# Two graph attention layers: the products of q on DVE instead of POOL

**Profiler page.** How to read it: one execution, slowest core, us unless ns; L and a number is a source line. 1 busy time by engine, 2 the same in 40 slices (tenths; PEclk the granted TensorE clock), 3 DMA queues, 4 the chain that set the end, 5 groups by cost and what they waited for, 6 DMA issues and landing times.

```text
span 546.7 us, 20019 instructions; the slowest of 8 cores (539.5 to 546.7 us)
## 1 busy us (share of the span) xinstructions
PE 469.7 (86%) x8982; PEld 425.2 (78%) x8982; DVE 438.2 (80%) x764; ACT 367.1 (67%) x496; POOL 269.4 (49%) x337
## 2 busy tenths in 40 slices
PE   2896898999998959799998998899989997878770
PEld 2785796887987959698987987798979886868770
DVE  0237569754888579998897999897998999999995
ACT  3235565574655398799883778799865877988604
POOL 0006449333176153866342895755426959674313
PEclk9998688888886669899998999799999997988895
DMA  7999011202005000000000000000000002110003
GB/s 221 303 309 318 34 42 40 79 2 78 2 9 149 2 3 2 2 3 4 2 3 3 2 3 2 2 2 2 3 3 2 2 4 79 41 41 2 3 4 153
DMA packets 11157, 26.84 MB, mean 49 GB/s; under 512 B 1216, under 2 KB 3392, under 8 KB 10944
## 3 DMA queue, kind: packets, MB, share of 16 engines
q1 hardware_dynamic: 9968, 24.45, 13.9%
q10 hardware_dynamic: 1104, 1.12, 0.7%
HBM read 21.37 MB, written 4.19 MB: 47 GB/s over the span
## 4 chain that ended last, share of the span: by engine, by line
DVE 42%; PE 36%; ACT 8%; issue 6%; POOL 4%; DMA 3%; ACTq 0%; POOLq 0%
PE acc L960 15%; DVE neg L724 9%; PE wide L996 8%; DVE pos L731 7%; ACT neg L472 5%; PE misc L983 5%; DVE sums L747 4%; DVE o L772 4%; DMA weight<-in_W 3%; DVE xs L803 3%; DVE total L757 3%; DVE y_parts L737 2%; POOL y L392 2%; DVE xs L786 2%; PE acc L996 1%
## 5 line engine op out<-in xcount | busy, mean ns | idle before, releaser
L472 ACT ACTIVATE neg<-s_ps,sd 128x1024 fp8e4<-128x1024 f32 x253 | 267.2, 1121 | 58.8 <-PE s_ps L933 58.8
L960 PE MATMUL acc<-y_parts,pos 128*128 128x65 f16 x4096 | 186.4, 199 | 26.1 <-DVE pos L731 21.1
L960 PEld LDWEIGHTS acc<-y_parts,pos 128*128 128x128 fp8e4 x4096 | 165.4, 102 | 46.7 <-DVE pos L731 23.5
L960 PE MATMUL acc<-y_parts,neg 128*128 128x65 f16 x4096 | 182.5, 199 | 0.0
L960 PEld LDWEIGHTS acc<-y_parts,neg 128*128 128x128 fp8e4 x4096 | 157.4, 101 | 0.0
L392 POOL TENSOR_TENSOR y<-h_ones,uvpq 128x260 f32<-128x260 f32 x128 | 119.3, 956 | 76.0 <-DVE y_parts L737 55.7
L724 DVE SCALAR_TENSOR_TENSOR neg<-neg,mask 128x512 int32<-128x512 int32 x128 | 95.9, 749 | 24.1 <-ACT neg L472 23.4
L731 DVE TENSOR_TENSOR pos<-neg,mask 128x512 int32<-128x512 int32 x128 | 110.0, 859 | 2.9
L400 POOL TENSOR_TENSOR y_parts<-y,y_parts 128x260 f16<-128x260 f32 x64 | 56.7, 906 | 74.5 <-ACT y_parts L480 74.5
L747 DVE TENSOR_TENSOR sums<-acc,uvpq 128x390 f32<-128x390 f32 (+1 forms) x97 | 49.0, 505 | 35.7 <-PE acc L960 35.4
L429 POOL TENSOR_TENSOR h_sum<-h_sum,h_ones 128x256 f32<-128x256 f32 x48 | 46.1, 980 | 2.2 <-POOL h_sum L429 2.0
(11 more groups left out here) (116 smaller groups left out, 447.8 us busy)
## 6 DMA issues: line engine op xcount, KB each, us to landing
adj_rows<-in_adjT SPq DMA_DIRECT2D x16, 512.0 KB, 9.4
xs<-in_x SPq DMA_DIRECT2D x8, 512.0 KB, 9.3
out_x<-xs SPq DMA_DIRECT2D x8, 512.0 KB, 2.8
xT<-in_xT SPq DMA_DIRECT2D x4, 512.0 KB, 12.6
xs<-in_xT SPq DMA_DIRECT2D x4, 512.0 KB, 16.2
weight<-in_W SPq DMA_DIRECT2D x3, 512.0 KB, 18.8
adj_rows<-in_W1T SPq DMA_DIRECT2D x1, 1024.0 KB, 6.8
neg<-in_W0T SPq DMA_DIRECT2D x1, 512.0 KB, 6.1
```

The lines of the kernel that those rows point to most:

```text
L472: nc.scalar.activation(neg[G % 2][:, t, :], s_ps[:, :], ACT.Sign, bias=sd[graph(u)][:, t, H + h:H + h + 1], saturate=False).then_inc(signe ...
L960: last = nc.tensor.matmul(acc[bank % ACCS][:, at:at + KD], edge[:, t, cols], y_parts[G % 2][:, k, t, part], start=(t == 0 and part == 0), ...
```

**Timings so far.**

- time, median of 3 runs: 547.43 us (546.93 to 547.62)
- the profiled execution: 548.8 us, span of its slowest core 546.7 us
- spans of the cores: 539.5 to 546.7 us
- PE (matmul) busy: 469.7 us, 86%
- DVE busy: 438.2 us, 80%, 764 instructions
- ACT busy: 367.1 us, 67%, 496 instructions
- POOL busy: 269.4 us, 49%, 337 instructions
- mean granted TensorE clock, slowest core: 0.887 of full

**Task.**

```python
x = x + GAT(x, adj; W_proj, W_att, b_att)      # GAT has a relu at its end in layer 0
x = layernorm(x)
x = layernorm(x + GAT(x, adj; W, a1, a2))

def GAT(x, adj):                                # 16 graphs of 1024 nodes, 512 features, 8 heads of 64
    xp = einsum('bnd,do->bno', x, W)            # h: the projected nodes, per head
    s = xh . a_src ; d = xh . a_dst             # a source and a target score of each node and head
    scores = leaky_relu(s_i + d_j + b, 0.2)
    scores = where(adj_ij > 0, scores, -1e30)   # about 1 of 64 pairs is an edge
    att = softmax_j(scores)
    return einsum('bhij,bhjk->bhik', att, xh)
```

**Modification.** POOL's `scale_head` makes only the product of v, as before in two instructions of 260 elements a partition. The product of q becomes one instruction of 520 elements on DVE (`scale_q`), in slot 1 of each head, for the head after it, ahead of that slot's edges; it has a semaphore of its own (`scaled_q`), on which ACT's rounding of q waits. DVE makes the low part of q itself, so its product follows that in the same queue.

```diff
--- before.py
+++ after.py
@@ -233,7 +233,9 @@
         normed = sem("normed")
 
         bounds = sem("bounds")
+        bounds_col = sem("bounds_col")
         scaled = sem("scaled")
+        scaled_q = sem("scaled_q")
         lo_v = sem("lo_v")
         weighted = sem("weighted")
         combined = sem("combined")
@@ -374,7 +376,6 @@
                 nc.gpsimd.tensor_copy(h_ones[q][:, :, :, K].rearrange("p t h -> p (t h)"),
                                       bound[q][:, 0:1].to_broadcast([P, T * H])).then_inc(bounds_col, 1)
 
-            bounds_col = sem("bounds_col")
             def scale_head(G):
 
                 u, h = divmod(G, H)
@@ -385,12 +386,11 @@
                     pool.wait_ge(bounds_col, u + 1)
                 if h == HEADS_HALF:
                     pool.wait_ge(high_copied, T * (u + 1))
-                for k, split in ((0, lo_v), (1, lo_q)):
-                    wait(pool, split, G)
-                    for tiles in TILE_HALVES:
-                        factor = uvpq[q][:, 2 + k, tiles, h:h + 1].to_broadcast([P, T // 2, KD])
-                        product = nc.gpsimd.tensor_tensor(y[:, k, tiles], h_ones[q][:, tiles, h, :], factor, ALU.mult)
-                    product.then_inc(scaled, 1)
+                wait(pool, lo_v, G)
+                for tiles in TILE_HALVES:
+                    factor = uvpq[q][:, 2, tiles, h:h + 1].to_broadcast([P, T // 2, KD])
+                    product = nc.gpsimd.tensor_tensor(y[:, 0, tiles], h_ones[q][:, tiles, h, :], factor, ALU.mult)
+                product.then_inc(scaled, 1)
 
             def low_part_v(G):
 
@@ -474,7 +474,7 @@
 
             def high_part(G, k):
 
-                act.wait_ge(scaled, 2 * G + k + 1)
+                act.wait_ge(scaled_q if k else scaled, G + 1)
                 if k == 0:
                     wait(act, attended, T * (G - 1))
                 nc.scalar.activation(y_parts[G % 2][:, k, :, 0, :], y[:, k], ACT.Copy).then_inc(rounded, 1)
@@ -730,6 +730,20 @@
                 dve.wait_ge(neg_made, NCHUNK * G + c + 1)
                 nc.vector.tensor_tensor(p32, n32, m32, ALU.bitwise_xor).then_inc(edges, 1)
 
+            def scale_q(G):
+
+                u, h = divmod(G, H)
+                q = graph(u)
+                if h == 0:
+                    dve.wait_ge(factors, u + 1)
+                    dve.wait_ge(low_copied, T * (u + 1))
+                    dve.wait_ge(bounds_col, u + 1)
+                if h == HEADS_HALF:
+                    dve.wait_ge(high_copied, T * (u + 1))
+                wait(dve, lo_q, G)
+                factor = uvpq[q][:, 3, :, h:h + 1].to_broadcast([P, T, KD])
+                nc.vector.tensor_tensor(y[:, 1], h_ones[q][:, :, h, :], factor, ALU.mult).then_inc(scaled_q, 1)
+
             def low_part_q(G):
 
                 yp = y_parts[G % 2]
@@ -858,6 +872,7 @@
             guard_top(0)
             guard_c(0)
             scale_factors(0)
+            scale_q(0)
             for c in range(NCHUNK):
                 if c < V_SIGNS:
                     sign_tile_v(T - V_SIGNS + c)
@@ -866,6 +881,7 @@
                     low_part_q(0)
                 pos_edges(0, c)
 
+            SCALE_Q_AT = 1
             EDGES_AT = {1: 0, 3: 1, 4: 2, 6: 3}
             for u in range(UNITS):
                 prep, ends = u + 1 < UNITS, u > 0
@@ -877,6 +893,8 @@
                         s = T * h + it
                         if G > 0 and it == 0:
                             weights(G - 1, slice(0, T), 3 * (G - 1))
+                        if ahead and it == SCALE_Q_AT:
+                            scale_q(G + 1)
                         if ahead and it in EDGES_AT:
                             neg_edges(G + 1, EDGES_AT[it])
                         if ahead and it == 4:
```

**Effect.** Slower: a run takes 0.88% more time than it did.

The changed kernel takes 553.70 us (median of 20 runs) against 547.02 us of the kernel before in as many. The ratio leaves out runs in which one die ran slower than the other at a lower granted clock, or which lay more than 1.5% above the fastest of their kernel, while the two medians hold all runs. It is 1.0088, 95% interval 1.0054 to 1.0123, which is +4.8 us on 547.4 us: slower, by 0.9%. A second, later comparison gave 1.0107 (1.0035 to 1.0180).

A forecast was written before the change was run, and what follows sets the result against it. The prediction took DVE to bound unit 3, and TensorE and DVE to alternate before; +2.7 us and +3.8 us less 5 us gave +1.5 us, so 549.0 us, 8 times in 10 between 541.5 and 555.5 us.

The forecast's parts named there:

- What bounds the kernel: DVE bounds unit 3, busy 120.56 of 131.00 us; in units 0 to 2 the limit alternates between TensorE and DVE.
- The price of the product: On DVE, 32 products of 520 elements at 0.78 us each add 25 us.
- The relief from POOL: About 61 us less POOL work, which stretches DVE's instructions, gives DVE back 13 us.
- Its rival: Each removed POOL product returns 0.36 us to DVE, repaying 23 of 25 us: 544.4 us; over 0.2% faster had chance 0.36.
- net load: On DVE, added products less the relief from POOL come to 12 us, 0.38 us per head.
- Which instructions POOL stretches: POOL stretches DVE's work; pos edges take 0.66 us with POOL idle, up to 1.17 us beside a POOL instruction.
- The share on the path: Seven products in unit 3 cost +2.7 us; about 40% of 25 in units 0 to 2 cost +3.8 us.
- The credit of 5 us for shorter waits: ACT's 6.0 us wait for POOL's y and part of DVE's 23.4 us for ACT's signs shrink: -5 us.
- The sum: Over the whole kernel, path costs less the credit for shorter waits give +1.5 us.

**Why the prediction missed a part.**

The direction was right (slower), and the time lay inside the range, but the shift was forecast as +1.6 us and is +4.8 us. Point by point:

- **What bounds the kernel.** Said: DVE bounds unit 3, DVE and TensorE take turns in the rest. It held. DVE is 86.84 us busy in the 89.4 us of heads 23 to 30, seven heads of unit 3. With one more product a head on DVE, which nobody waits for, it is 4.4 us busier there, and the stretch is 4.4 us longer. Outside this unit only a part of such work is paid (see the share below).
- **The price of the product.** Said: 32 x 0.78 = 25 us. It measured 25.8 us, 807 ns each.
- **The relief from POOL.** Said: 13 us. This term was mis-sized. It is 19.3 us: DVE's other groups fell from 438.2 to 418.9 us. Doing the same POOL work again in the changed kernel (54.8 us more of it) put 15.7 us back on DVE, 0.29 us for each us of POOL. The prediction took 0.22 from an estimate of the stretched instructions, in which it put the stretch of a pos edge at 0.18 us where its own two numbers, 859 and 660 ns, give 0.20. Its rival had 0.36 us back for each POOL product that goes; it is 19.3 / 64 = 0.30. The net load is therefore +6.5 us and not +12.
- **Which instructions POOL stretches.** Said: those of DVE, the pos edges as the example. In the kernel before, these edges (inputs neg and mask, both in SBUF) have 658 / 694 / 1171 ns as shortest, median and longest, while the statistics, with one SBUF input, stay at 679 / 686 / 689 ns. The read of the accumulators, with one input in PSUM and one in SBUF, took 554 ns before and 555 ns after 64 us of POOL had gone. The Trainium skill, page "SBUF — State Buffer", section "Who interferes with whom", says that a DVE instruction with two SBUF inputs contends with a GpSimd instruction that reads SBUF, and one with at most one SBUF input outside the 2-port modes does not; for these three groups this trace agrees. One SBUF input doesn't always spare an instruction: the `mask` copy took 0.69 us with POOL idle and 1.17 us beside POOL, and `den`, on 8 elements a partition, 0.17 us and 0.48 to 0.60 us. No row shows whether these two ran in a 2-port mode.
- **The share on the path.** Said: +2.7 us in unit 3 and +3.8 us in units 0 to 2, 6.5 of 12 us, or 0.54. For load alone it held: with 22.8 us of DVE work added and nobody waiting for it, the kernel took 13.6 us more, and 10.9 to 13.4 us on cores of equal clock, a share of 0.48 to 0.59. In heads 23 to 30 the changed kernel measured +2.9 us, near the forecast 2.7, but by another sum: 2.05 us more DVE busy time and 0.85 us more DVE idle time, and the prediction had no such idle time.
- **The credit of 5 us for shorter waits: this step failed.** Said: ACT's 6.0 us for POOL's y and part of DVE's 23.4 us for signs would be saved. ACT's wait for y rose to 39.2 us instead (31.3 for the product of q), and DVE's wait for signs stayed at 22.6 us. Unit 0 alone is shorter, by 1.4 us over its heads, and most of that is POOL's relief and no shorter wait (see below). The prediction looked at the product as work for two queues and not at its consumer: POOL had mostly made it before ACT came to it (ACT waited for POOL's products 7 times, 6.0 us in all), whereas in DVE's slot 1 it stands behind the fills, `total`, `den` and `inv` of the head before.
- **The sum.** It came to +1.5 us because two errors of opposite sign met: the net load was too high by 5.5 us, which is 3.0 us at the forecast share of 0.54, and the credit of 5 us didn't come. By the measured net load and that share the load is worth 3.5 us; the rest of the 4.8 us is the product's place. That the forecast shift was as small as +1.6 us, and still had the right sign, is in part luck.

These timeline lines of DVE, POOL and ACT show the wait, in unit 3 of the changed kernel (start, duration, in brackets the idle time before and what ended it; TensorE's lines are left out):

```profile
498.83 1.11 ACT L472 ACTIVATE neg<-s_ps,sd 128x1024 fp8e4<-128x1024 f32 x1
499.02 1.87 POOL L400 TENSOR_TENSOR y_parts<-y,y_parts 128x260 f16<-128x260 f32 x2 [8.08 <-ACT y_parts L480]
499.34 1.03 DVE L800 TENSOR_TENSOR xs<-o,xs 128x512 f32<-128x512 f32 x1
500.41 1.03 DVE L817 SCALAR_TENSOR_TENSOR xs<-h_mean,empty,xs 128x512 f32<-128x512 f32 x1
500.97 1.99 POOL L392 TENSOR_TENSOR y<-h_ones,uvpq 128x260 f32<-128x260 f32 x2
501.37 0.42 DVE L761 TENSOR_TENSOR sums<-acc,uvpq 128x260 f32<-128x260 f32 x1
501.70 0.77 DVE L817 SCALAR_TENSOR_TENSOR xs<-h_mean,empty,xs 128x512 f32<-128x512 f32 x1
502.40 1.12 DVE L771 TENSOR_TENSOR total<-sums 128x520 f32<-128x520 f32 x1
503.56 0.17 DVE L774 TENSOR_SCALAR den<-total 128x8 f32<-128x8 f32 x1
503.76 0.20 DVE L776 RECIPROCAL inv<-den 128x8 f32<-128x8 f32 x1
503.88 0.65 DVE L745 TENSOR_TENSOR y<-h_ones,uvpq 128x520 f32<-128x520 f32 x1
504.45 0.69 DVE L724 SCALAR_TENSOR_TENSOR neg<-neg,mask 128x512 int32<-128x512 int32 x1
504.56 0.65 ACT L480 ACTIVATE y_parts<-y 128x520 f16<-128x520 f32 x1 [4.63 <-DVE y L745]
505.11 5.11 ACT L472 ACTIVATE neg<-s_ps,sd 128x1024 fp8e4<-128x1024 f32 x5
```

ACT stands still for 4.63 us while DVE works off its queue; only then do its next five signs follow.

**The main cause.** DVE, the engine that bounds the last quarter and is on the path for much of the rest, has 6.5 us more to do: 25.8 us of new products less 19.3 us that POOL's absence gives back. In heads 23 to 30 work added to DVE is paid in full: 4.4 us more of it, which nobody waited for, made that stretch 4.4 us longer. Over the whole kernel the same run had 22.8 us more DVE work and took 560.25 us against 546.61 us of the kernel before, on cores of equal clock 10.9 to 13.4 us more. At that rate 6.5 us are worth 3.1 to 3.8 us, an estimate, of the 4.4 to 5.8 us by which the changed kernel stands above the kernel before on cores of equal clock. With the product cut to an eighth at the same place, ACT still waits 20.1 us for it, and the kernel took 538.17 us, 5.4 to 7.0 us less than the kernel before at equal clock.

**The second part** is the product's place. Put at the end of the head before, where ACT seldom waits for it (9.2 us in all), the kernel took 551.13 us, on a chip where the changed one took 553.85 us and the kernel before 547.18 us. On cores of equal clock it is 2.5 to 4.1 us over before and the changed kernel 4.4 to 5.8 us. So load has somewhat more than half of the loss and place the rest, 1.7 to 2.7 us.

**Unit 0** is 1.4 us shorter in the changed kernel. It gains this between heads 0 and 1 (17.3 us before, 15.7 us changed), where POOL ran four instructions of 260 elements in a row for the products of v and q, 4.23 us, and now runs two for v, 2.12 us. The pos edge, `o` and `xs` of DVE that ran beside the last two took 1.00, 1.11 and 1.20 us before, and 0.69, 0.74 and 0.69 us with POOL done: 1.2 us of the 1.6. With the change in unit 3 alone POOL runs all four there, and the gain is absent (17.3 us on core 5 again).

**What stays open** is how much of the cost of the place is ACT's wait. With the product made at the end of the head before, heads 23 to 30 of one core take 1.7 us less than in the changed kernel: 0.65 us of DVE busy time, and 1.05 us of DVE idle time, of which 0.9 us is a shorter wait for signs (0.8 us after 1.7). The busy time goes with a product that meets POOL less often: 12 of its 32 instances took 0.99 us or more in the changed kernel, and none when it is made early (mean 807 and 707 ns). No run moved one without the other, and outside this stretch the two weren't told apart.

**What to carry to other kernels.**

Work moved to the engine that bounds a stage costs its duration less what the other engine's silence gives back: measure that relief on the instructions that are stretched (here 0.29 to 0.30 us of DVE for each us of POOL). Expect all of the rest on the path in a stretch that this engine bounds, and about half over this kernel as a whole. Then look at who consumes the result: where the product enters an in-order queue late, its consumer, itself in order, stands still with all that is behind it. A credit for waits that a change shortens needs a wait that ends on the moved work; here that was 6.0 us in all, and the new one was 31.3 us.

**What the hardware showed.**

POOL's stretch of a pos edge is all or nothing. Of 128 pos edges in the kernel before, 65 took 0.66 to 0.69 us and 63 took 0.95 to 1.17 us, none between. In the changed kernel, with 64 us less of POOL, 84 are short and 44 long, at the same two sizes. The step is 0.3 to 0.5 us, less than the POOL instructions beside it (0.91 to 0.98 us in the mean), and it doesn't shrink with the instruction: `den`, with 8 elements a partition, goes from 0.17 us to 0.48 to 0.60 us. The same program also ran its cores at several mean granted clocks (0.88 to 0.95 of full), with 543.4 us at 0.890 to 0.894 and 534.8 us at 0.936 to 0.943 for the kernel before. In profiled cores of the changed kernel the difference lay in unit 0: over 75 to 190 us core 5 was granted 0.78 and core 7 0.94 (2.4 GHz is 1.0), and core 7 had reached head 7 9.7 us earlier (193.6 against 203.3 us), of which it had gained 2.3 us before head 0. TensorE was busy 99.05 us there on core 7 for 1887 matmuls, and 109.89 us on core 5 for 1871.
